# Decoder layer on eight cores: the first tile of x loaded between the halves of the latent weights

## The chip, the cores and the metric

The kernel runs on the 8 cores of one Trainium2 chip. Every core runs the same program on its own half of the tokens of one batch entry, and no core exchanges data with another. The metric is device time of the slowest core, in microseconds.

## The reference, cut to what matters

A decoder layer in fp32 with the norm behind each block: latent attention, cross attention, a gated mixture of experts. The change touches only the first step of the first block and the bias rows of the second:

```python
# x: (512, 512) of one batch entry, H = 16 heads
q   = rms_norm(x @ wq_a, q_a_norm_w) @ wq_b      # latents of 192 columns
ckv = x @ wkv_a                                  # 128 latent columns and 64 of the shared key
c, k_pe = ckv[:, :128], ckv[:, 128:]
kv  = rms_norm(c, kv_a_norm_w) @ wkv_b
# rope on q_pe and k_pe, softmax attention over 512 keys, @ wo
# x1 = layernorm(x + attention)
# cross attention: q = ln(x1 @ Wq + bq), keys and values of a context of 64 rows, with biases bk, bv, ..., bo
```

## The kernel before, in words

The tokens stand in four tiles of 128 (TT = 4); the first two (QT = 2) are the core's own queries, the other two serve as keys only. The latent weights "wa" are 512x384 (AW = 384) and come from memory in two halves of 256 rows, each 384 KB. A tile of x is 256 KB.

Each fp32 operand of a product is split into a rounded part ("hi", made by ScalarE, ACT) and the remainder ("lo", made by VectorE, DVE, or GpSimd, POOL), and a product is three passes: hi by hi, hi by lo, lo by hi. The steps of the opening, with the lines of the profile:

- SyncE (SP) issues the loads in a written order (L292 to L306): wa's first half, its second half, tile 0 of x, tile 1 of x, then after a wait for a GpSimd memset the six bias rows ("rows_raw", L297), then tiles 2 and 3 of x in one transfer, then the first weights of the heads, tables and context. "x_loaded2" is signalled by the bias rows and by the last x transfer; TensorE (PE) waits for both (32).
- PE runs 26 warm-up matmuls of 128 columns (L563), then `turn_x(0)`, `turn_x(1)`, `project_x(0)`, `turn_x(2)`, `turn_x(3)`, `project_x(1)` to `project_x(3)`. `turn_x` (L336) is four transposes. `project_x` (L346, L349, L352) is the three passes of four matmuls over the 512 rows of the weights; it waits at its head for both halves of the rounded weights.
- ACT: `split_wa(0)` and `split_wa(1)` (L672) round the halves of wa; `keep_x(t)` (L610) rounds the turned tile; `root_mean_squares(t)` (squares at L618, root at L623) needs project_x(t); between them stand `split_qk(0)` (L709), the rounding of the bias rows (L823) and `split_qk(1)` (L709).
- DVE: `split_wa` (L903) and `split_x(t)` (L869) make the remainders; `less_means` on the bias row of the queries (a reduction at L1016, a subtraction at L1018, 1x512 each) signals "centred"; `scale(t)` (L875 to L879) multiplies the latents of tile t by the reciprocal root.
- Behind them PE turns the scaled query latents (L380), adds x to the attention output by `seed(0)` (L362), and turns the scaled key latents (L388), which need all four `scale` steps. Everything of the heads follows.

Each engine works its instructions off in the order of the program, so an engine's wait holds what is written behind it. ACT's order around the change before is: split_wa(0), split_wa(1), keep_x(0), keep_x(1), root_mean_squares(0), keep_x(2), keep_x(3), split_qk(0), wait for "centred" of 2, rounding of the bias rows, root_mean_squares(1), split_qk(1), root_mean_squares(2), root_mean_squares(3).

Of the kernel before, what the change touches and what calls it, by code (L numbers as in the profile page):

```python
# [39 lines left out]
X_SCALE = float(HD) ** -0.5  # L40
X_EPS = 1e-06

WARM_UP = 26
BIASES = 6


# [71 lines left out]
def attention_phase(nc, kept, dram):  # L118
# [7 lines left out]
    with ExitStack() as ctx:  # L126
# [81 lines left out]
        def q_bank(j):  # L208
# [3 lines left out]
        latent, value = M[:, 0:NQ], TR[0][:, 0:NQ]  # L212

        s = {n: m.sem(n) for n in (
            "wa_loaded", "small_loaded", "tab_loaded", "x_loaded0", "x_loaded1", "x_loaded2", "wqk_loaded0", "wqk_loaded1",
            "wvo_loaded0", "wvo_loaded1", "wa_more_loaded", "wa_hi_kept", "wa_lo_kept", "set",
            "first_q", "first_kept", "keys_copied",
            "xT_done", "xT_hi_kept", "xT_lo_kept", "qc_done", "squared", "rooted", "inverted", "scaled", "pe_kept",
# [10 lines left out]
        def heads_of(ap):  # L229
            return ap.rearrange("p (h d) -> p h d", d=HD)  # L230
# [24 lines left out]
        @block.sync  # L255
        def _(sp):
            def load_qk(j):

                if j >= 2:
                    sp.wait_ge(s["wqk_lo_kept"], j - 1)  # L260
                sp.dma_start(wqk_raw[:, j % 2, :], dram["wqk"][j]).then_inc(s[f"wqk_loaded{j % 2}"], 16)

            def load_vo(j):
                if j >= 2:
                    sp.wait_ge(s["wvo_lo_kept"], j - 1)
                sp.dma_start(wvo_raw[:, j % 2, :], dram["wvo"][j]).then_inc(s[f"wvo_loaded{j % 2}"], 16)

            def swap(j):

                sp.wait_ge(s["q_kept"], j)  # L270
                if j > 1:
                    sp.wait_ge(s["q_turned"], j)
                else:
                    sp.wait_ge(s["first_q"], 4)
                for e, r in ((0, NOPE), (1, 0)):
                    for a, b in ((r, r + HALF), (r + HALF, r)):
                        sp.dma_start(q_swap[a:a + HALF, e, :], q_raw[b:b + HALF, e, :]).then_inc(s["q_swapped"], 16)

            def load_x(u, tiles):
                sp.dma_start(x_in[:, tiles, :], dram["x"].rearrange("(t p) d -> p t d", p=P)[:, tiles, :])\  # L280
                  .then_inc(s[f"x_loaded{u}"], 16)

            def copy_rotated_keys():

                sp.wait_ge(s["abT_hi_kept"], 5)
                sp.wait_ge(s["abT_lo_kept"], 5)
                for part in (k_hi, k_lo):
                    for e, r in ((0, NOPE), (1, 0)):
                        sp.dma_start(f32(part[r:r + ROPE, 1, e, :]), f32(part[r:r + ROPE, 0, e, :])).then_inc(s["keys_copied"], 16)

            wa = dram["wa"].rearrange("(k p) n -> p k n", p=P)
            sp.dma_start(wa_raw[:, 0:DT // 2, :], wa[:, 0:DT // 2, :]).then_inc(s["wa_loaded"], 16)  # L292
            sp.dma_start(wa_raw[:, DT // 2:, :], wa[:, DT // 2:, :]).then_inc(s["wa_more_loaded"], 16)
            load_x(0, slice(0, 1))
            load_x(1, slice(1, 2))
            sp.wait_ge(s["rows_set"], 1)
            sp.dma_start(rows_raw[0:BIASES, :], dram["xrows"]).then_inc(s["x_loaded2"], 16)  # L297
            load_x(2, slice(2, TT))
            load_qk(0)
            sp.dma_start(norm_w[:, :], dram["norm_w"]).then_inc(s["small_loaded"], 16)  # L300
            load_qk(1)
            sp.dma_start(ktab[:, :, :, :], dram["rope_tok"]).then_inc(s["small_loaded"], 16)
            sp.dma_start(tab[:, :, :, :], dram["rope_T"]).then_inc(s["tab_loaded"], 16)
            for dst, name in ((ctx_in[:, :], "ctx"), (ln_wb[:, :, :], "xln_wb"),
                              (head_mask[:, :, :], "head_mask"), (vmask[:, :, :], "vmask")):
                sp.dma_start(dst, dram[name]).then_inc(s["context_loaded"], 16)  # L306
            load_vo(0)
            wkv = dram["xwkv"].rearrange("(k p) j n -> p k j n", p=P)
            sp.wait_ge(s["xT_done"], TT)
            sp.dma_start(xwkv, wkv[:, :, 0:2, :]).then_inc(s["stage_loaded"], 16)  # L310
            load_qk(2)
            load_qk(3)
            for g in range(2):
                sp.dma_start(v_in[g], wkv[:, :, 2 + g, :]).then_inc(s["v_loaded"], 16)
            load_vo(1)
            swap(1)
            copy_rotated_keys()
            for j in range(2, PAIRS):

                if j + 2 < PAIRS:  # L320
                    load_qk(j + 2)
                swap(j)
                load_vo(j)
                if j == 4:
                    sp.wait_ge(s["kv_done"], 1)
                    sp.dma_start(stage[:, :, :], dram["xwq"].rearrange("(k p) n -> p k n", p=P))\
                      .then_inc(s["stage_loaded"], 16)
            sp.wait_ge(s["xwq_lo_kept"], DT)
            sp.dma_start(stage[:, :, :], dram["xwo"].rearrange("(k p) n -> p k n", p=P)).then_inc(kept["xwo_loaded"], 16)

        @block.tensor
        def _(pe):
            def turn_x(t):
                pe.wait_ge(s[f"x_loaded{min(t, 2)}"], 16 if t < 2 else 32)
                for d in range(DT):
                    mm = pe.transpose(XB[t][:, d * P:(d + 1) * P], x_in[:, t, d * P:(d + 1) * P], ident[:, :])  # L336
                mm.then_inc(s["xT_done"], 1)

            def project_x(t):

                o = 0 if t < QT else QR
                tokens = slice(t * P, (t + 1) * P)
                pe.wait_ge(s["xT_hi_kept"], t + 1)
                pe.wait_ge(s["wa_hi_kept"], 2)
                for d in range(DT):
                    pe.matmul(QC[t][:, o:AW], xT_hi[:, d, tokens], wa_hi[:, d, o:AW], start=d == 0, stop=False)  # L346
                pe.wait_ge(s["wa_lo_kept"], 2)
                for d in range(DT):
                    pe.matmul(QC[t][:, o:AW], xT_hi[:, d, tokens], wa_lo[:, d, o:AW], start=False, stop=False)  # L349
                pe.wait_ge(s["xT_lo_kept"], t + 1)  # L350
                for d in range(DT):
                    mm = pe.matmul(QC[t][:, o:AW], xT_lo[:, d, tokens], wa_hi[:, d, o:AW], start=False,  # L352
                                   stop=d == DT - 1)
                mm.then_inc(s["qc_done"], 1)
# [207 lines left out]
            for _ in range(WARM_UP):  # L562
                pe.matmul(QC[0][:, 0:P], ident[:, :], ident[:, :], start=True, stop=True)  # L563
            turn_x(0)
            turn_x(1)
            project_x(0)
            turn_x(2)
            turn_x(3)
            for t in range(1, TT):
# [37 lines left out]
        def _(act):  # L607
            def keep_x(t):
                act.wait_ge(s["xT_done"], t + 1)
                act.activation(xT_hi[:, :, t * P:(t + 1) * P], XB[t][:, :].rearrange("p (d q) -> p d q", d=DT),  # L610
                               ACT.Copy).then_inc(s["xT_hi_kept"], 1)
# [57 lines left out]
            def split_wa(u):  # L669
                act.wait_ge(s["wa_more_loaded" if u else "wa_loaded"], 16)  # L670
                part = slice(u * DT // 2, (u + 1) * DT // 2)
                act.activation(wa_hi[:, part, :], wa_raw[:, part, :], ACT.Copy).then_inc(s["wa_hi_kept"], 1)  # L672
# [139 lines left out]
            act.activation(warm[:, 0:1], eps_a[:, 0:1], ACT.Sqrt)  # L812
            act.activation(ident_r[:, :], ident[:, :], ACT.Copy).then_inc(s["set"], 1)
            split_wa(0)
            split_wa(1)
            keep_x(0)
            keep_x(1)
            root_mean_squares(0)
            keep_x(2)
# [46 lines left out]
        def _(dve):  # L866
            def split_x(t):
                dve.wait_ge(s["xT_hi_kept"], t + 1)
                dve.tensor_tensor(xT_lo[:, :, t * P:(t + 1) * P], XB[t][:, :].rearrange("p (d q) -> p d q", d=DT),  # L869
                                  f32(xT_hi[:, :, t * P:(t + 1) * P]), ALU.subtract).then_inc(s["xT_lo_kept"], 1)  # L870
# [29 lines left out]
            def split_wa(u):  # L900
                dve.wait_ge(s["wa_hi_kept"], u + 1)
                part = slice(u * DT // 2, (u + 1) * DT // 2)
                dve.tensor_tensor(wa_lo[:, part, :], wa_raw[:, part, :], f32(wa_hi[:, part, :]), ALU.subtract)\  # L903
                   .then_inc(s["wa_lo_kept"], 1)
# [118 lines left out]
            dve.memset(eps_a[:, 2:3], X_EPS).then_inc(s["set"], 1)  # L1023
            dve.memset(q_swap[:, :, :], 0.0).then_inc(s["set"], 1)
            split_wa(0)
            split_wa(1)
            split_x(0)
            split_x(1)
            dve.wait_ge(s["x_loaded2"], 32)
            less_means(heads_of(rows_raw[0:1, :]), mean[0:1, 0:XH], s["centred"], 0)  # L1030
            scale(0)
            split_x(2)
            split_x(3)
            scale(1)
            dve.wait_ge(s["small_loaded"], 32)
            for j in range(2):
# [1132 lines left out]
```

## Time and profile before

| | |
|---|---|
| time, median of 3 runs | 273.26 us (273.02 to 274.19) |
| profiled execution, its time | 274.35 us |
| profiled execution, span of its slowest core (core 2) | 272.5 us |
| spans of the 8 cores | 268.8 to 272.5 us |
| PE busy, share of the span | 91% |
| DVE, ACT, POOL busy | 73%, 59%, 56% |
| mean DMA rate over the span | 107 GB/s |

The time is the span of the slowest core and what lies around it (1.85 us in the profiled execution). PE's busy time counts matmuls whose ends are modelled. The profile is that of core 2; where another core is meant, the row's group says so.

### The profile page before, as it was taken

Reading aid. Unit: us, or ns where it says so; the run is one execution under the profiler, and the core shown is the slowest. Engines: PE = TensorE matmul, PEld = TensorE weight load, DVE = VectorE, ACT = ScalarE, POOL = GpSimd, SP = SyncE. Lnnn points to the kernel's source line nnn. Section 1 sums busy time; section 2 is a strip of 40 time slices with the busy share of each in tenths; the row PEclk is TensorE's granted clock in tenths of the full one; section 3 lists DMA queues with packets and bytes.
Section 4 is the critical chain, followed back from the end, with each engine's and each line's share of the span. In section 5 each row is a group of like instructions: output and inputs, shape, how many; then the busy total and the mean of one; then the engine's idle time right before and its main releaser. Section 6 shows DMA issues by size and latency. Waiting matters only on the chain. (4 is left out here: it accounts for less than half of the span.)

```text
span 272.5 us, 4361 instructions; the slowest of 8 cores (268.8 to 272.5 us)
## 1 busy us (share of the span) xinstructions
PE 246.9 (91%) x1499; PEld 207.3 (76%) x1499; DVE 198.4 (73%) x389; ACT 161.2 (59%) x317; POOL 153.0 (56%) x123
## 2 busy tenths in 40 slices
PE   7898777999998989999989889979899999999991
PEld 7796555769687767888867757846779999999991
DVE  1478766566839889898999754698575999785734
ACT  3288676766755938686857842455675734532442
POOL 3046569339348293797678645329233699863420
PEclk9999797999999999999999999999999999999999
DMA  5899541223105330121200054910029476342002
GB/s 127 256 308 282 163 97 51 51 113 114 54 10 165 146 115 0 35 84 41 78 0 1 0 156 109 318 48 0 0 49 288 156 227 211 106 154 77 4 1 77
DMA packets 15634, 29.10 MB, mean 107 GB/s; under 512 B 2582, under 2 KB 5206, under 8 KB 15612
## 3 DMA queue, kind: packets, MB, share of 16 engines
q1 hardware_dynamic: 15532, 28.69, 34.7%
q8 instruction: 12, 0.20, 0.3%
q0 software_dynamic: 80, 0.13, 0.2%
q14 instruction: 10, 0.08, 0.1%
HBM read 26.85 MB, written 0.52 MB: 100 GB/s over the span
## 5 line engine op out<-in xcount | busy, mean ns | idle before, releaser
L1619 POOL TENSOR_TENSOR gu_lo<-gu_raw,gu_hi 128x512 fp32r<-128x512 f32 (+1 forms) x24 | 31.4, 1333 | 5.7 <-ACT gu_hi L1608 5.7
L1120 POOL TENSOR_TENSOR wvo_lo<-wvo_raw,wvo_hi 128x1280 fp32r<-128x1280 f32 x8 | 23.6, 2949 | 18.7 <-ACT wvo_hi L702 18.7
L713 ACT ACTIVATE X<-X,neg_max 128x512 f32<-128x512 f32 x32 | 21.1, 660 | 16.8 <-DVE neg_max L937 15.5
L1741 PE MATMUL GU<-xT_hi,gu_hi 128*128 128x256 f32 x112 | 28.2, 284 | 0.0
L1741 PE MATMUL GU<-xT_hi,gu_lo 128*128 128x256 f32 x112 | 28.0, 282 | 0.0
L954 DVE TENSOR_TENSOR pT_lo<-TR,pT_hi 128x512 fp32r<-128x512 f32 x32 | 21.9, 684 | 6.6 <-ACT pT_hi L720 6.4
L949 DVE TENSOR_SCALAR probs<-X,inv 128x512 f32<-128x512 f32 x32 | 24.0, 751 | 1.1
L937 DVE TENSOR_REDUCE neg_max<-X 128x1 f32<-128x512 f32 x32 | 21.8, 680 | 1.8 <-PE X L441 1.8
L458 PE MATMUL TR<-ident,probs 128*128 128x128 f32 x128 | 19.9, 279 | 3.1 <-DVE probs L949 1.5
L1741 PEld LDWEIGHTS GU<-xT_hi,gu_hi 128*128 128x128 f32 x112 | 21.4, 191 | 0.7 <-ACT xT_hi L93 0.4
L1741 PEld LDWEIGHTS GU<-xT_hi,gu_lo 128*128 128x128 f32 x112 | 21.4, 191 | 0.3
L2009 POOL TENSOR_TENSOR fh_lo<-h,fh_hi 128x256 fp32r<-128x256 f32 x12 | 9.8, 819 | 20.3 <-DVE fh_hi L1893 20.3
L472 PE MATMUL M<-pT_hi,c_hi 128*128 128x256 f32 x64 | 19.1, 299 | 2.2 <-DVE pT_lo L954 2.2
L720 ACT ACTIVATE pT_hi<-TR 128x512 fp32r<-128x512 f32 x32 | 18.5, 597 | 4.3 <-PE TR L458 4.1
L1115 POOL TENSOR_TENSOR wqk_lo<-wqk_raw,wqk_hi 128x640 fp32r<-128x640 f32 x8 | 13.0, 1624 | 13.6 <-ACT wqk_hi L709 13.6
L458 PEld LDWEIGHTS TR<-ident,probs 128*128 128x128 f32 x128 | 15.4, 143 | 6.9 <-issue 2.9
L1836 ACT ACTIVATE silu<-GU,bias 128x256 f32<-128x256 f32 x16 | 7.5, 474 | 21.5 <-PE GU L1741 21.5
L441 PE MATMUL X<-k_hi,q_hi 128*128 128x512 f32 x32 | 15.8, 495 | 2.6 <-DVE q_lo L897 1.7
L472 PE MATMUL M<-pT_lo,c_hi 128*128 128x256 f32 x64 | 18.0, 282 | 0.0
L472 PE MATMUL M<-pT_hi,c_lo 128*128 128x256 f32 x64 | 18.0, 282 | 0.0
L1741 PE MATMUL GU<-xT_lo,gu_hi 128*128 128x256 f32 x112 | 18.0, 283 | 0.0
L250 POOL TENSOR_TENSOR q_lo<-q_rot,q_hi 128x512 fp32r<-128x512 f32 x7 | 9.0, 1284 | 14.2 <-ACT q_hi L679 14.2
(388 smaller groups left out, 792.2 us busy)
## 6 DMA issues: line engine op xcount, KB each, us to landing
gu_raw<-in_wgu_dram SPq DMA_DIRECT2D x6, 1024.0 KB, 7.2
wvo_raw<-in_wvo_dram SPq DMA_DIRECT2D x8, 640.0 KB, 4.7
dn_raw<-in_wdn_dram SPq DMA_DIRECT2D x6, 512.0 KB, 6.8
wqk_raw<-in_wqk_dram SPq DMA_DIRECT2D x8, 320.0 KB, 7.7
stage<-in_xwkv_dram SPq DMA_DIRECT2D x1, 1024.0 KB, 10.4
stage<-in_xwq_dram SPq DMA_DIRECT2D x1, 1024.0 KB, 8.4
stage<-in_xwo_dram SPq DMA_DIRECT2D x1, 1024.0 KB, 5.7
gu_raw<-in_wsu_dram SPq DMA_DIRECT2D x2, 512.0 KB, 3.8
```

The costliest lines, as they stand in the source:

```text
L441: mm = pe.matmul(S[t][:, :], lhsT, rhs, start=i == 0, stop=i == 2)
L458: mm = pe.transpose(TR[t][:, k * P:(k + 1) * P], probs[:, t, k * P:(k + 1) * P], ident[:, :])
L472: mm = pe.matmul(latent, lhsT, rhs, start=k == 0 and i == 0, stop=k == TT - 1 and i == 2)
L713: act.activation(S[t][:, :], S[t][:, :], ACT.Exp, bias=neg_max[:, n % 2, t:t + 1], scale=1.0, accum_out=total[:, n % 2, t:t + 1]).then_inc ...
L720: act.activation(pT_hi[:, :, t * P:(t + 1) * P], TR[t][:, :].rearrange("p (k q) -> p k q", k=TT), ACT.Copy).then_inc(s["pT_hi_kept"], 1)
L937: dve.tensor_reduce(neg_max[:, n % 2, t:t + 1], S[t][:, :], AX.X, ALU.max, negate=True)\
L949: dve.tensor_scalar(probs[:, t, :], S[t][:, :], inv[:, n % 2, t:t + 1], None, ALU.mult)\
L954: dve.tensor_tensor(pT_lo[:, :, t * P:(t + 1) * P], TR[t][:, :].rearrange("p (k q) -> p k q", k=TT), f32(pT_hi[:, :, t * P:(t + 1) * P]), ...
L1115: pool.tensor_tensor(wqk_lo[:, j % 2, :], wqk_raw[:, j % 2, :], f32(wqk_hi[:, j % 2, :]), ALU.subtract)\
L1120: pool.tensor_tensor(wvo_lo[:, j % 2, :], wvo_raw[:, j % 2, :], f32(wvo_hi[:, j % 2, :]), ALU.subtract)\
L1619: op = pool.tensor_tensor(gu_lo[:, k % 2, d, 0:width(k)], gu_raw[:, k % 2, d, 0:width(k)], f32(gu_hi[:, k % 2, d, 0:width(k)]), ALU.subtract)
L1741: mm = pe.matmul(GU[k % 2 * HT + a][:, u * NQ:(u + 1) * NQ], lhsT, rhs, start=i == 0, stop=i == len(steps) - 1)
```

## The change

SP issues tile 0 of x between the two halves of wa, and the bias rows behind all of x, with a semaphore of their own ("rows_loaded"). PE runs project_x(0) ahead of turn_x(1); inside project_x the wait for the rounded weights stands in the loop, so that the first two matmuls need the first half only. ACT and DVE take tile 0 between the halves of wa. On DVE the wait for the bias rows and `less_means` move from ahead of scale(0) to ahead of scale(1), behind split_x(2) and split_x(3). There are 22 warm-up matmuls in place of 26.

```diff
-WARM_UP = 26
+WARM_UP = 22
...
             sp.dma_start(wa_raw[:, 0:DT // 2, :], wa[:, 0:DT // 2, :]).then_inc(s["wa_loaded"], 16)
+            load_x(0, slice(0, 1))
             sp.dma_start(wa_raw[:, DT // 2:, :], wa[:, DT // 2:, :]).then_inc(s["wa_more_loaded"], 16)
-            load_x(0, slice(0, 1))
             load_x(1, slice(1, 2))
+            load_x(2, slice(2, TT))
             sp.wait_ge(s["rows_set"], 1)
-            sp.dma_start(rows_raw[0:BIASES, :], dram["xrows"]).then_inc(s["x_loaded2"], 16)
-            load_x(2, slice(2, TT))
+            sp.dma_start(rows_raw[0:BIASES, :], dram["xrows"]).then_inc(s["rows_loaded"], 16)
...
-                pe.wait_ge(s[f"x_loaded{min(t, 2)}"], 16 if t < 2 else 32)
+                pe.wait_ge(s[f"x_loaded{min(t, 2)}"], 16)
...
-                pe.wait_ge(s["wa_hi_kept"], 2)
                 for d in range(DT):
+                    pe.wait_ge(s["wa_hi_kept"], 1 + d // (DT // 2))
                     pe.matmul(QC[t][:, o:AW], xT_hi[:, d, tokens], wa_hi[:, d, o:AW], start=d == 0, stop=False)
...
             turn_x(0)
+            project_x(0)
             turn_x(1)
-            project_x(0)
             turn_x(2)
...
             split_wa(0)
+            keep_x(0)
             split_wa(1)
-            keep_x(0)
             keep_x(1)
...
             split_wa(0)
+            split_x(0)
             split_wa(1)
-            split_x(0)
             split_x(1)
-            dve.wait_ge(s["x_loaded2"], 32)
-            less_means(heads_of(rows_raw[0:1, :]), mean[0:1, 0:XH], s["centred"], 0)
             scale(0)
             split_x(2)
             split_x(3)
+            dve.wait_ge(s["rows_loaded"], 16)
+            less_means(heads_of(rows_raw[0:1, :]), mean[0:1, 0:XH], s["centred"], 0)
             scale(1)
```

## Rows read from the trace of the kernel before

**Rows 1.** Cores view: span, mean granted clock of TensorE.
```profile
core 0: 270.9 us, clock 0.993
core 1: 269.2 us, clock 0.994
core 2: 272.5 us, clock 0.986
...
core 6: 268.8 us, clock 0.994
```

**Rows 2.** Timeline, core 2, loads and warm-up: start, duration, engine, line, tiles, [idle before <-releaser].
```profile
2.00 7.75 PE L563 MATMUL X<-ident 128*128 128x128 f32 x52 [2.00 <-PEq L2024]
...
8.70 0.84 ACT L672 ACTIVATE xwq_hi<-qc 128x768 fp32r<-128x768 f32 x1 [2.14 <-DMA qc<-in_wa_dram]
...
9.57 0.96 DVE L903 TENSOR_TENSOR xwq_lo<-qc,xwq_hi 128x768 fp32r<-128x768 f32 x1 [2.03 <-ACT xwq_hi L672]
...
9.99 0.66 PE L336 MATMUL Y<-ident,stage 128*128 128x128 f32 x4 [0.24 <-DMA stage<-in_x_dram]
10.68 0.60 ACT L610 ACTIVATE wvo_hi<-Y 128x512 fp32r<-128x512 f32 x1 [1.14 <-PE Y L336]
```

**Rows 3.** Windows view, core 2: busy (count) by engine, PEclk, DMA share, GB/s.
```profile
8.00:9.75 1.75, 1.75 (x16) 1.56 (x14) 0.18 (x1) 0.84 (x1) 0.00 (x0) 1.00 0.91 270
```

**Rows 4.** Timeline, core 0: the transposes of tile 0 of x.
```profile
10.63 0.60 PE L336 MATMUL Y<-ident,stage 128*128 128x128 f32 x4
```

**Rows 5.** Timeline, core 2: PE's passes on tile 0, the next transposes.
```profile
12.73 0.87 PE L349 MATMUL X<-xwq_lo,wvo_hi 128*128 128x384 f32 x4
...
14.15 0.60 PE L336 MATMUL QK<-ident,stage 128*128 128x128 f32 x4
```

**Rows 6.** Timeline, core 2, DVE: less_means, then split_x(2) and split_x(3).
```profile
13.46 0.66 DVE L1016 TENSOR_REDUCE mean<-rows_raw 1x16 f32<-1x512 f32 x1
...
14.16 0.68 DVE L1018 SCALAR_TENSOR_TENSOR rows_raw<-mean,rows_raw 1x512 f32<-1x512 f32 x1
...
16.18 0.68 DVE L869 TENSOR_TENSOR wvo_lo<-QK,wvo_hi 128x512 fp32r<-128x512 f32 x1
...
16.78 0.68 DVE L869 TENSOR_TENSOR wvo_lo<-M,wvo_hi 128x512 fp32r<-128x512 f32 x1
```

**Rows 7.** Timeline, core 2, ACT: from the squares of tile 0 to the last root.
```profile
14.35 0.33 ACT L618 ACTIVATE sq_junk<-X 128x192 f32<-128x192 f32 x1 [1.52 <-PE X L352]
...
16.85 0.62 ACT L823 ACTIVATE rows<-rows_raw 64x512 fp32r<-64x512 f32 x1
...
17.37 0.31 ACT L618 ACTIVATE sq_junk<-X 128x192 f32<-128x192 f32 x1
...
18.89 0.26 ACT L618 ACTIVATE sq_junk<-TR 128x128 f32<-128x128 f32 x1
...
19.27 0.29 ACT L623 ACTIVATE rms<-ssq,eps_a 128x1 f32<-128x1 f32 x1
...
20.40 0.29 ACT L623 ACTIVATE rms<-ssq,eps_a 128x1 f32<-128x1 f32 x1
```

**Rows 8.** Timeline: the turning of the key latents on core 2, then 0, 1, 6.
```profile
21.33 0.66 PE L388 MATMUL TR<-ident,qc 128*128 128x128 f32 x4
...
21.39 0.66 PE L388 MATMUL TR<-ident,qc 128*128 128x128 f32 x4
...
21.15 0.66 PE L388 MATMUL TR<-ident,qc 128*128 128x128 f32 x4
...
20.65 0.66 PE L388 MATMUL TR<-ident,qc 128*128 128x128 f32 x4
```

**Rows 9.** Windows view, core 2: around its two slow stretches.
```profile
26.00:29.00 3.00, 1.32 (x9) 1.11 (x9) 2.33 (x3) 2.90 (x7) 2.14 (x3) 1.00 1.05 316
29.00:33.00 4.00, 4.00 (x15) 3.04 (x13) 3.06 (x6) 2.03 (x6) 2.15 (x3) 0.57 0.46 153
...
43.00:47.00 4.00, 3.78 (x13) 3.15 (x14) 2.76 (x5) 2.11 (x5) 4.00 (x3) 0.57 0.25 82
```

More of the change, by code:

```diff
@@ L214, in attention_phase @@
         s = {n: m.sem(n) for n in (
-            "wa_loaded", "small_loaded", "tab_loaded", "x_loaded0", "x_loaded1", "x_loaded2", "wqk_loaded0", "wqk_loaded1",
+            "wa_loaded", "small_loaded", "tab_loaded", "x_loaded0", "x_loaded1", "x_loaded2", "rows_loaded", "wqk_loaded0", "wqk_loaded1",
             "wvo_loaded0", "wvo_loaded1", "wa_more_loaded", "wa_hi_kept", "wa_lo_kept", "set",
```

## The prediction

> **What bounds the kernel now.** I read the cores view first, because the time is that of the slowest core. Spans run from 268.8 to 272.5 us, and the mean granted clock of the slowest core is the lowest [rows 1]. Then the timeline of the opening on the slowest core, engine by engine, and for other cores the few lines that fix when their opening ends. The windows view gives the granted clock.
>
> The opening ends, for this purpose, when PE turns the key latents (L388): it needs all four scaled tiles, and the heads follow from it. That is at 21.33 us on core 2 [rows 8]. Does a delay there reach the end? Cores 6 and 1 turn the key latents at 20.65 and 21.15, and their spans are 268.8 and 269.2 [rows 1, 8]: 0.5 us later at the start, 0.4 later at the end. So I pass a delay on in full. No load is waited for behind the opening that would swallow it, since what the heads wait for next is made by the engines themselves.
>
> Where does 21.33 come from? ACT's last root starts at 20.40 and L388 follows 0.93 later [rows 7, 8]. ACT's last two roots start 1.13 apart, though squares and root of one key tile need only 0.38 between them [rows 7]: there ACT waits for PE's products. So the opening now runs at PE's pace, from the landing of x and wa on.
>
> **Part 1: loads, warm-up, tile 0.** The transposes of tile 0 start at 9.99 on core 2, where PE had been waiting a little for the load, and at 10.63 on core 0 [rows 2, 4], where the row shows no wait: there the warm-up was still running. x's first tile now lands ahead of wa's second half, so the warm-up decides everywhere. Four matmuls less: in the last 1.75 us of the warm-up 16 records passed, two to a matmul, so 0.22 us each and 0.87 for four [rows 3]; by the mean over the whole warm-up, 7.75 / 26, it would be 1.19 [rows 2]. The late ones are those that run at the full clock, so I take 0.87. On core 2 the warm-up ends at 9.75, transposes overlap its end by some 0.16, and tile 0 is turned from 8.72; on core 0 from 9.76.
>
> What this buys is small, since the second half of wa is late now. It lands where tile 0 landed, the bytes ahead of it being the same: about 9.98 in place of about 8.68 on core 2 [rows 2]. ACT takes tile 0 0.69 after the transposes start, is free 0.50 later (a 0.60 instruction whose successor starts 0.10 before its end, as 16.85 + 0.62 against 17.37 [rows 7]), then rounds the half. DVE starts 0.87 behind ACT and needs 0.96 [rows 2]. Call W the time at which both remainders of wa stand: on core 2 the landing decides, W = 9.98 + 0.87 + 0.96 = 11.8; on core 0 ACT's queue decides, W = 9.76 + 0.69 + 0.50 + 0.87 + 0.96 = 12.8. The first hi pass lies before W and costs nothing on the path. The waits inside the loop of matmuls add 12 checks of a semaphore that has mostly passed: 0 to 0.05 us each as a bound, none of it on the path, since PE has over 2 us of slack from here (part 2).
>
> **Part 2: tile 1 and the bias rows.** Behind W, PE does two passes of tile 0 before turn_x(1): 12.73 to 14.15, 1.42 us [rows 5]. Add 0.69 + 0.50 for turning and keeping tile 1, and ACT's squares of tile 0 start at S = W + 2.61; they started at 14.35 [rows 7]. That is 14.4 on core 2. So far the change is neutral there.
>
> Now the moved step. Before, DVE did less_means from 13.46 to 14.84, while ACT and DVE waited for PE's product [rows 6, 7]: hidden. After, DVE has scale(0), which needs the root of tile 0, then split_x(2), split_x(3), and only then less_means. Counting from S: split_x(2) at S + 1.83 (16.18 - 14.35), split_x(3) 0.60 later, the reduction 0.60 after that (S + 3.03), the subtraction 0.70 later, its end at + 0.68: S + 4.41 [rows 6, 7]. The rows' own load is 12 KB behind 512 KB of x that had landed by 13.46, so it does not bind.
>
> ACT waits for this in the middle of its order. Its rounding of the rows starts at S + 4.44, root_mean_squares(1) 0.52 later at S + 4.96. From there to the squares of tile 2 1.52 (17.37 to 18.89, with the rounding of the head weights between), 0.38 to their root, 0.19 to the next squares, 0.38 to the last root: S + 7.43 [rows 7]. PE's products are ready: before, the last product was there at about 20.0 (the last root at 20.40 less 0.38), 5.9 us behind turn_x(2) at 14.15 [rows 5, 7]; now turn_x(1) at S - 1.2 is followed by one tile's turning more (0.4), so the last product comes at about S + 5.1, some 2 us before ACT takes it. The stall is now ACT's, held by DVE. GpSimd's remainder of the second head weights is 2 us later too, with its reader far away.
>
> The last root then starts at W + 10.04, and L388 0.93 behind it: on core 2 at 22.8 against 21.33, **+1.5 us**; on core 0 at 23.8 against 21.39, **+2.4 us** [rows 8]. The other six cores, with warm-ups ending between these, come to about +2. Spans: core 2 272.5 + 1.5 = 274.0, core 0 270.9 + 2.4 = 273.3 [rows 1]. In the profiled execution, whose time was 274.35, that gives 275.85. That execution lay 1.1 above the median of 273.26, and which core is slowest changes with the clock, so against the median I add between 1.5 and 2.4: I take 1.8, nearer to core 2's figure because the slowest core carries the time. **275.1 us.**
>
> **The clock.** Core 2's row shows full clock (2.4 GHz) at 26 to 29, with PE busy 1.32 of 3.00 us, and a mean of 0.57 in the next four microseconds, so half clock (1.2 GHz) for most of it; again at 43 to 47 [rows 9]. Core 0 and core 1 part by 0.24 at L388 and by 1.7 at the end; a stretch at the low level is worth about 1.4 us, and core 2's second one 1.6 more than core 0 [rows 1, 8]. The change puts a new gap of about 1.7 us on PE, between the end of project_x(3) and the scaled query latents. The Trainium skill (TensorE: Matmul & The Clock Gate, Part 1) says that the array drops to half clock after an idle stretch and comes back with sustained work. The trace agrees as far as rows 9 go; by that rule the new gap can cost a further stretch, which is the second rival below, and without it the sum stands.
>
> **Rivals.**
> *A low-clock stretch more* on the slowest core, after the new gap or in the opening, where PE now idles in several pieces: 275.1 + 1.4 = 276.5. For it: two like gaps did it on core 2. Against: core 1 went through the same first gap with no loss to see in its span. 0.17.
> *Mostly covered:* the slack behind the opening takes up a third or more of the delay, or the slowest core is spared one stretch that it had: 273.26 + 1.8 - 1.4 = 273.7, within 0.5%. For it: spans of the same program differ by 3.7 us. Against: cores 6 and 1 pass the delay on. 0.16.
> *Faster:* the moved opening shifts PE's gaps against the clock so that no core meets a low stretch. Core 2 had two, worth 1.4 + 1.6 = 3.0; with the delay of 1.5 the time is 273.26 - 3.0 + 1.5 = 271.8. It decides once the slowest core is spared 2.9 us. Against: all eight cores would have to be spared. 0.05.
> *It doesn't do what it says:* if PE set the pace as before, turn_x(1) would start project_x(1) between 0.4 us earlier (core 2) and 0.6 later: 272.9 to 273.9, no change. This needs less_means off ACT's path, against the written order. 0.05.
> *The forecast* holds 0.57, its own range 274.2 to 276.0.
>
> **How the numbers follow.** A difference of 0.5%, 1.37 us, is about what a measurement of this kernel can tell from none. Slower than 274.6: most of the forecast (0.52) and the first rival (0.17), 0.69. Within: the rest of the forecast, the second and fourth, 0.26. Faster: 0.05. The range for 8 in 10 goes from 273.6 to 276.7, leaving out half of the rival of the clock, and the faster one.
>
> **What the profile of the changed kernel would show.** L672's second instance at about 10 us or later; L610's first ahead of it. L1016 at about S + 3.0 (17.4 on core 2) in place of 13.46. L823 at 18.9 in place of 16.85, with idle time before it put down to DVE's L1018. No wait of ACT for PE at L352's last product. PE idle 1.5 to 2 us ahead of L380. L388 at 22.8 to 23.8. If L823 doesn't wait for L1018, the price of part 2 is wrong; if L388 is later as said and the end is not, the passing on is wrong; if cores show clocks far from 0.99, the rivals decide.

## The result and the profile after

The changed kernel is slower: 277.41 us median (276.09 to 278.54) against 273.20, a ratio of 1.014 (95% interval 1.0113 to 1.0168). Beside the last experiments, on their chip, it was 277.27 against 273.98, 1.0125 (1.0093 to 1.0157). The forecast was 275.1 with a range to 276.7: the sign was right, the forecast change less than half of the one measured first (1.8 against 4.2 us; 3.3 in the second timing), and the time lies outside the range of 273.6 to 276.7. Three executions in a slower state, with longer spans at a lower clock (292.1 us of the mean moved alone, 288.8 of the rounding later, 277.27 of the kernel before), are left out of the ratios.

The cores view of the changed kernel, which answers to [rows 1]:

```profile
core 0: 272.5 us, clock 0.982
core 1: 272.3 us, clock 0.987
core 2: 274.2 us, clock 0.980
core 3: 274.4 us, clock 0.978
core 4: 272.3 us, clock 0.980
core 5: 276.0 us, clock 0.980
core 6: 272.6 us, clock 0.978
core 7: 272.3 us, clock 0.981
```

Five cores stand within 0.3 us of 272.4; before, five stood at 268.8 to 269.2. And no core has a mean clock above 0.987, where before seven of eight had 0.992 or more. The mean of the eight spans went from 269.9 to 273.3. So there are two things to find: what every core lost, and why the clock fell on all of them. The profiled execution took 277.76 us.

The opening of core 1, a core that kept the full clock up to 22 us, by its timeline (start, duration, engine, line). It answers to [rows 2, 5, 6, 7, 8]:

```profile
2.00 6.93 PE L563 MATMUL X<-ident 128*128 128x128 f32 x44 [2.00 <-PEq L2024]
...
8.76 0.60 PE L336 MATMUL Y<-ident,stage 128*128 128x128 f32 x4
9.40 0.60 ACT L610 ACTIVATE wvo_hi<-Y 128x512 fp32r<-128x512 f32 x1 [3.58 <-PE Y L336]
9.89 0.84 ACT L672 ACTIVATE xwq_hi<-qc 128x768 fp32r<-128x768 f32 x1
...
11.77 0.98 PE L349 MATMUL X<-xwq_lo,wvo_hi 128*128 128x384 f32 x4 [0.37 <-DVE xwq_lo L903]
...
14.42 0.32 ACT L618 ACTIVATE sq_junk<-X 128x192 f32<-128x192 f32 x1
...
16.25 0.68 DVE L869 TENSOR_TENSOR wvo_lo<-QK,wvo_hi 128x512 fp32r<-128x512 f32 x1
...
17.11 1.56 POOL L1115 TENSOR_TENSOR wqk_lo<-wqk_raw,wqk_hi 128x640 fp32r<-128x640 f32 x1 [13.24 <-ACT wqk_hi L709]
...
17.44 0.66 DVE L1016 TENSOR_REDUCE mean<-rows_raw 1x16 f32<-1x512 f32 x1
...
18.14 1.07 DVE L1018 SCALAR_TENSOR_TENSOR rows_raw<-mean,rows_raw 1x512 f32<-1x512 f32 x1
...
19.24 0.63 ACT L823 ACTIVATE rows<-rows_raw 64x512 fp32r<-64x512 f32 x1 [2.22 <-DVE rows_raw L1018]
19.78 0.30 ACT L618 ACTIVATE sq_junk<-X 128x192 f32<-128x192 f32 x1
...
21.73 0.44 PE L380 MATMUL QK<-ident,qc 128*128 128x128 f32 x2 [2.11 <-DVE qc L879]
...
22.25 0.29 ACT L623 ACTIVATE rms<-ssq,eps_a 128x1 f32<-128x1 f32 x1
...
23.29 1.07 PE L388 MATMUL TR<-ident,qc 128*128 128x128 f32 x4
```

ACT stands still for 2.22 us until DVE's L1018 has run, and behind that PE stands still for 2.11 us until DVE has scaled the queries. The key latents are turned at 23.29; before, on this core, at 21.15 [rows 8]. How far does this delay go? The reciprocals of the softmax (L942) are good marks, since both kernels run the same ones. Core 1 before, at three of them:

```profile
31.17 0.14 DVE L942 RECIPROCAL inv<-total 128x1 f32<-128x1 f32 x1
...
40.77 0.16 DVE L942 RECIPROCAL inv<-total 128x1 f32<-128x1 f32 x1 [0.72 <-ACT X L713]
...
147.46 0.16 DVE L942 RECIPROCAL inv<-total 128x1 f32<-128x1 f32 x1 [0.16 <-ACT X L713]
```

The same three on core 1 of the changed kernel:

```profile
33.48 0.14 DVE L942 RECIPROCAL inv<-total 128x1 f32<-128x1 f32 x1
...
43.74 0.16 DVE L942 RECIPROCAL inv<-total 128x1 f32<-128x1 f32 x1 [0.79 <-ACT X L713]
...
150.46 0.17 DVE L942 RECIPROCAL inv<-total 128x1 f32<-128x1 f32 x1 [0.17 <-ACT X L713]
```

2.14 us late at the key latents, 2.31, 2.97, then 3.00, and the span is 3.1 longer. What the opening loses nothing gives back, and a further 0.9 is lost between 23 and 44 us, of it 0.7 between the first two marks. The windows view of core 1 of the changed kernel shows the place (last columns: granted clock, DMA share, GB/s):

```profile
13.00:22.00 9.00, 6.89 (x53) 6.64 (x52) 5.41 (x16) 5.75 (x20) 2.09 (x2) 1.00 1.01 316
22.00:30.00 8.00, 7.92 (x36) 6.42 (x34) 6.02 (x16) 5.55 (x12) 4.93 (x5) 0.57 0.86 255
```

After PE's gap the granted clock is the low one (1.2 GHz) for most of 22 to 30, and full again at the first mark; before, this core kept 2.4 GHz from 2 to 266 us. How a loss at 22 to 30 comes to show only between the marks at 33 and 44 was not traced; that it belongs to the low stretch rests on the comparison of cores further below. Seven of the eight cores show a low stretch that begins between 21 and 25. Cores 3 and 5 have one in the opening too, at 12 to 17. Core 5, the slowest, is the one core without the stretch at 22 to 30, and has two more later; its rows:

```profile
12.00:16.00 4.00, 3.77 (x15) 3.68 (x16) 0.17 (x1) 0.18 (x1) 0.00 (x0) 0.57 0.88 264
...
33.00:37.00 4.00, 4.00 (x15) 3.12 (x14) 3.10 (x6) 1.95 (x5) 1.88 (x3) 0.57 0.09 38
46.00:50.00 4.00, 3.13 (x10) 2.53 (x10) 2.69 (x5) 2.11 (x6) 4.00 (x3) 0.58 0.28 82
```

### The profile page after: what moved, and what is told of

Same layout as the page of the kernel before. It is cut to its first block and busy times, and to the rows that moved or that the text cites. A ratio compares the mean times of both kernels' runs of the same rounds, so it can differ in the third digit from the quotient of the medians.

```text
span 276.0 us, 4345 instructions; the slowest of 8 cores (272.3 to 276.0 us)
## 1 busy us (share of the span) xinstructions
PE 248.0 (90%) x1491; PEld 207.9 (75%) x1491; DVE 198.7 (72%) x389; ACT 161.2 (58%) x317; POOL 152.7 (55%) x123
## 5 line engine op out<-in xcount | busy, mean ns | idle before, releaser
L954 DVE TENSOR_TENSOR pT_lo<-TR,pT_hi 128x512 fp32r<-128x512 f32 x32 | 21.9, 683 | 6.4 <-ACT pT_hi L720 6.2
L1115 POOL TENSOR_TENSOR wqk_lo<-wqk_raw,wqk_hi 128x640 fp32r<-128x640 f32 x8 | 13.0, 1620 | 17.9 <-ACT wqk_hi L709 17.9
L1741 PEld LDWEIGHTS GU<-xT_hi,gu_hi 128*128 128x128 f32 x112 | 21.4, 191 | 0.7 <-ACT xT_hi L93 0.4
L1741 PEld LDWEIGHTS GU<-xT_hi,gu_lo 128*128 128x128 f32 x112 | 21.4, 191 | 0.3
L1836 ACT ACTIVATE silu<-GU,bias 128x256 f32<-128x256 f32 x16 | 7.5, 474 | 21.5 <-PE GU L1741 21.5
```

The costliest lines, as they stand in the source:

```text
L954: dve.tensor_tensor(pT_lo[:, :, t * P:(t + 1) * P], TR[t][:, :].rearrange("p (k q) -> p k q", k=TT), f32(pT_hi[:, :, t * P:(t + 1) * P]), ...
L1741: mm = pe.matmul(GU[k % 2 * HT + a][:, u * NQ:(u + 1) * NQ], lhsT, rhs, start=i == 0, stop=i == len(steps) - 1)
```

## The experiments

All were timed beside the kernel before on the same chip. The table takes, from one profile each, the mean over the eight cores of L388's start, the number of cores with a low clock in each place, and the largest span. "Low past 41" counts cores at the low clock anywhere from 41 to 52 us; the low clock at the very end of every kernel (265 us and later) is left out, and so is a second stretch at 36 to 41, which 12 of the cores with one from 21 to 26 had.

| kernel | ratio to before (95%) | L388, mean | low 11-16 | low from 21-26 | low from 28-35, none from 21-26 | low past 41 | largest span |
|---|---|---|---|---|---|---|---|
| before | 1 | 21.03 | 0 | 0 | 2 | 2 | 272.5 |
| changed | 1.0140 (1.0113-1.0168) | 23.95 | 2 | 7 | 1 | 1 | 276.0 |
| changed, again | 1.0125 (1.0093-1.0157) | 23.75 | 1 | 7 | 1 | 0 | 275.2 |
| changed, mean put back | 1.0032 (1.0008-1.0056) | 22.23 | 2 | 0 | 1 | 2 | 272.8 |
| before, mean moved alone | 1.0107 (1.0067-1.0147) | 23.48 | 0 | 3 | 5 | 2 | 275.0 |
| changed, rounding later | 1.0008 (0.9987-1.0028) | 22.53 | 4 | 0 | 3 | 1 | 272.8 |
| changed, one gap filled | 1.0111 (1.0070-1.0152) | 24.11 | 2 | 0 | 7 | 1 | 275.1 |
| changed, both gaps filled | 1.0177 (1.0148-1.0206) | 24.03 | 3 | 0 | 0 | 7 | 276.2 |
| before, gap of the scores filled | 1.0055 (1.0035-1.0076) | 21.43 | 0 | 0 | 0 | 6 | 273.8 |
| changed, 26 warm-ups | 1.0128 (1.0103-1.0152) | 24.96 | 0 | 8 | 0 | 0 | 275.4 |
| before, 22 warm-ups | 1.0010 (0.9991-1.0028) | 21.87 | 3 | 0 | 5 | 1 | 272.7 |
| mean put back, 26 warm-ups | 1.0076 (1.0051-1.0101) | 22.93 | 0 | 0 | 8 | 4 | 273.8 |
| turn_x(1) inside, 22 warm-ups | 0.9963 (0.9938-0.9988) | 21.01 | 0 | 0 | 3 | 1 | 271.6 |
| turn_x(1) inside, 26 warm-ups | 0.9999 (0.9987-1.0012) | 21.92 | 0 | 0 | 2 | 1 | 272.4 |

**One part undone: the mean put back.** Every other part of the change stays.

```diff
             split_x(1)
+            dve.wait_ge(s["rows_loaded"], 16)
+            less_means(heads_of(rows_raw[0:1, :]), mean[0:1, 0:XH], s["centred"], 0)
             scale(0)
             split_x(2)
             split_x(3)
-            dve.wait_ge(s["rows_loaded"], 16)
-            less_means(heads_of(rows_raw[0:1, :]), mean[0:1, 0:XH], s["centred"], 0)
             scale(1)
```

> The changed kernel with one part undone: the mean of the bias row is taken on DVE ahead of scale(0) again. Theory 1 (the moved mean holds ACT's roots, and the gap this opens on PE brings the low clock): ACT's rounding of the bias rows comes right behind the head weights, PE's gap ahead of the query latents falls from about 2.1 us to under 0.5, the key latents are turned at 21.2 to 21.8, no core shows a granted clock of 0.5 at 22 to 30, and the time falls back to 273.0 to 274.2. Rival (the loads, the 22 warm-up matmuls and the order around tile 0 cost the time): the key latents come early, but the time stays at 276 or above. A core or two may still show a low clock at 13 to 16.

274.51 against 274.09. Core 1 of this kernel, by its timeline:

```profile
17.43 0.62 ACT L823 ACTIVATE rows<-rows_raw 64x512 fp32r<-64x512 f32 x1
...
20.37 0.38 PE L380 MATMUL QK<-ident,qc 128*128 128x128 f32 x2
...
20.57 0.28 ACT L618 ACTIVATE sq_junk<-TR 128x128 f32<-128x128 f32 x1 [0.42 <-PE TR L352]
```

ACT waits for PE again, no longer for DVE, the gap on PE is gone, and no core has a low clock between 16 and 28. Theory 1 holds. Time and opening are above what was expected (274.2, and 21.2 to 21.8 at L388). Two cores had the low clock at 12 to 16 and came to 23.1; the other six came to 21.9 in the mean, still 0.9 behind the kernel before. That is what the rest of the change costs: PE's second pass of tile 0, the first that needs wa's remainder, starts hardly earlier (12.33 against 12.43, mean of these six and of the eight before), and ACT's squares of tile 0 come 2.6 us after it instead of 1.6: ACT keeps tile 1 ahead of them, and turn_x(1) now stands behind project_x(0).

**That part alone: the mean moved in the kernel before.**

```diff
             split_x(1)
-            dve.wait_ge(s["x_loaded2"], 32)
-            less_means(heads_of(rows_raw[0:1, :]), mean[0:1, 0:XH], s["centred"], 0)
             scale(0)
             split_x(2)
             split_x(3)
+            dve.wait_ge(s["x_loaded2"], 32)
+            less_means(heads_of(rows_raw[0:1, :]), mean[0:1, 0:XH], s["centred"], 0)
             scale(1)
```

> The kernel before with one part of the change alone: the mean of the bias row moved from ahead of scale(0) to ahead of scale(1). Theory 1: ACT's last root is late by about 1.4 us, so the key latents are turned at 22.2 to 22.8 in place of 20.65 to 21.4, PE has a gap of 1.3 us or more ahead of the query latents, several cores show the low clock between 22 and 30, and the time is 275.0 to 276.5. Rival: within 0.7 of the kernel before.

276.78 against 274.09, 1.0107. Core 2, by its timeline:

```profile
18.84 0.63 ACT L823 ACTIVATE rows<-rows_raw 64x512 fp32r<-64x512 f32 x1 [2.22 <-DVE rows_raw L1018]
...
21.32 0.44 PE L380 MATMUL QK<-ident,qc 128*128 128x128 f32 x2 [1.70 <-DVE qc L879]
```

The same stall of 2.22 us, with PE idle 1.70 instead of 2.11. Time and opening are beyond what was expected: 276.8 against at most 276.5, and L388 at 22.8 to 24.4 (the last on cores whose clock fell before it) against 22.2 to 22.8. The clock fell at 22 on three cores and from 30 to 32 on the other five. The times of the two complementary parts add up: 1.07% and 0.32% make 1.39%, and the whole change measured 1.40% and 1.25%. In part that is chance, since the openings do not: 2.45 and 1.20 us at L388 against 2.92.

**ACT's wait or DVE's work?** The rounding of the bias rows, with its wait, moved on ACT behind `keep_query_latents()`; DVE's order stays as changed.

```diff
             split_qk(0)
-            act.wait_ge(s["centred"], 2)
-            act.activation(rows[:, :], rows_raw[:, :], ACT.Copy).then_inc(s["rows_kept"], 1)
             root_mean_squares(1)
...
             keep_query_latents()
+            act.wait_ge(s["centred"], 2)
+            act.activation(rows[:, :], rows_raw[:, :], ACT.Copy).then_inc(s["rows_kept"], 1)
```

> The changed kernel with ACT's rounding of the bias rows, and its wait, moved behind the rounding of the query latents. DVE's order stays as changed: the mean still stands ahead of scale(1). If it is ACT's wait in front of the roots that costs: ACT does root_mean_squares(1) to (3) at PE's pace, key latents at 21.4 to 22.4, PE's gap ahead of L380 under 0.5, no low clock at 22 to 30, time 273.8 to 275.0. If DVE's 1.4 us for the mean ahead of scale(1) is the cost by itself: key latents at 23 or later, 276 or above.

274.08 against 273.98: no difference from the kernel before, although DVE still does the mean ahead of scale(1) and four cores had the low clock at 12 to 16. PE's gap ahead of L380 is under 0.5 on all cores. On the four without the early low clock L388 comes at 21.5 to 22.5, as with the mean put back (21.4 to 22.4). It is ACT's wait in front of the roots that costs, and DVE's 1.4 to 1.8 us of work there are nearly free.

**PE's gap filled**, ACT's stall left as it is.

```diff
             for t in range(1, TT):
                 project_x(t)
+            for _ in range(8):
+                pe.matmul(Y[1][:, 0:P], ident[:, :], ident[:, :], start=True, stop=True)
             turn_query_latents()
```

> The changed kernel with eight idle matmuls of 128 columns (0.22 us each) behind project_x(3), in PE's gap ahead of the query latents. ACT's stall stays as it is. If the low clock behind the gap is worth time of its own: the key latents are turned as late as in the changed kernel (23.3 to 24), fewer than half of the cores show a low clock at 22 to 30, and the time is 275.0 to 276.2. If the low clock costs nothing there, since the stretch waits for other engines anyway: 277 to 277.8 with the clock high.

276.66, 1.0111, above the 275.0 to 276.2 that was expected if the low clock costs time of its own. The clock stays high from 22 to 29 on all eight cores, so the gap is what brought it down there. But the gain is small and within the intervals, and now seven cores show the low clock a few microseconds later. Core 1, windows view and a line of its timeline:

```profile
22.00:30.00 8.00, 6.56 (x43) 5.14 (x41) 7.01 (x20) 6.91 (x18) 6.02 (x6) 1.00 0.77 243
31.00:35.00 4.00, 3.95 (x12) 3.05 (x12) 1.74 (x3) 2.21 (x6) 2.34 (x4) 0.57 0.14 57
...
31.05 0.73 PE L441 MATMUL X<-k_hi,q_hi 128*128 128x512 f32 x1 [1.68 <-DVE q_lo L899]
```

The gap ahead of the first scores, 1.68 us of waiting for DVE's remainder of the queries, is as long in the kernel before; here the low clock comes behind it.

**Both gaps filled**, and **the gap of the scores filled in the kernel before.**

```diff
             seed(1)
+            for _ in range(7):
+                pe.matmul(S[0][:, 0:P], ident[:, :], ident[:, :], start=True, stop=True)
             for t in range(QT):
                 scores(0, t)
```

> The changed kernel with idle matmuls in both gaps of PE: eight behind project_x(3) as before, and seven more ahead of the first scores (the gap of 1.7 us in which PE waits for DVE's remainder of the first queries). ACT's stall stays. Theory (the time beyond the late opening is what PE loses at the low clock): no core shows a low clock between 22 and 34, key latents at 23.3 to 24 apart from cores with a low clock at 13 to 16, and the time is that of the kernel before plus the 2.2 us of the opening less what the kernel before itself loses at the low clock: 274.5 to 275.8, clearly under the 276.7 with one gap filled. Rival (a low clock in these light stretches costs little): 276.5 or above though the clock is full.

> The kernel before with nothing but seven idle matmuls of 128 columns ahead of the first scores. If the low clock that some cores show from 28 to 32 and from 41 to 46 sets the slowest core: the stretch at 28 to 32 is gone, and the time falls by 0.5 to 1.5 us (to 272.3 to 273.5). If the low stretch costs nothing, or the matmuls get in the way of the scores: within 0.3, or slower by 0.3.

Both expectations failed: 279.26 (1.0177) and 275.53 (1.0055), slower instead of faster. No core was at the low clock between 17 and 41, as meant. Two things came instead. First, a low stretch came between 42 and 52, on seven and six cores. Core 1 with both gaps filled:

```profile
30.00:34.00 4.00, 3.93 (x24) 3.16 (x23) 2.94 (x5) 2.88 (x8) 3.01 (x4) 1.00 0.75 215
44.00:52.00 8.00, 6.07 (x20) 4.80 (x20) 4.85 (x9) 3.85 (x9) 6.27 (x4) 0.57 0.13 41
```

Second, the copies of the swapped queries landed later. GpSimd's step that waits for them, on core 1, first with the gap of the scores filled:

```profile
37.67 1.29 POOL L240 TENSOR_TENSOR q_swap<-q_swap,tab 128x512 f32<-128x512 f32 x1 [3.71 <-DMA q_swap<-q_raw]
```

and in the kernel before:

```profile
36.14 1.27 POOL L240 TENSOR_TENSOR q_swap<-q_swap,tab 128x512 f32<-128x512 f32 x1 [2.44 <-DMA q_swap<-q_raw]
```

All eight cores of both filled kernels waited 3.4 to 4.2 us there, and all eight before 2.4 to 2.6. That adds 1.2 us without any low clock: the two cores of the kernel with only the gap of the scores filled that kept full clock ran 249.3 us behind L388 instead of 248.05. On core 1 the first of the copies was issued at 32.62 against 32.37, as much later as its opening ended, and the slowest then took 3.1 us to land against 2.2. Why they took longer was not settled. So these two kernels don't give the price of the low clock by themselves, only that it comes back elsewhere.

**The warm-up.** The changed kernel with 26 matmuls; the kernel before with 22; the mean put back with 26. In each the only further edit is the constant.

> The changed kernel with 26 warm-up matmuls. If the warm-up sets when tile 0 is turned: that comes 0.9 us later than with 22 and the key latents too. If the shorter warm-up is what brings the low clock at 13 to 16 on some cores, no core shows it here, and the slowest core gains 1 to 2 us: 276.0 to 277.0 in all. If not: 277.5 to 278.5, slower by the 0.9.

> The kernel before with 22 warm-up matmuls and nothing else. Tile 0 lands at about 10 on most cores, so PE idles some 1 us longer ahead of it. If a shorter warm-up alone brings the low clock at 12 to 16: some cores show it, their key latents 1.5 us later, and the time is 0.3 to 1.5 us above the kernel before. If the broken-up passes on tile 0 are needed too: no core shows it, and the time is within 0.5 of before.

> The changed kernel with the mean put back ahead of scale(0) and with 26 warm-up matmuls. Tile 0 is turned 0.9 us later than with 22, key latents at 22.2 to 23.0, no core with a low clock at 12 to 16. If those cores made the slowest core with 22: 274.0 to 274.8, no slower than with 22 in spite of the later start. If the low clock there is harmless: 275.0 to 275.6, slower by the 0.9.

The first measured 277.25 (1.0128), the second 273.90 (1.0010), the third 275.72 (1.0076). All three show one thing clearly: the low clock at 12 to 16 goes with the shorter warm-up. Over all profiles it stands on 17 of 64 cores with 22 matmuls and on none of 48 with 26, and also on three cores of the kernel before with nothing but that constant changed. It costs its core 1.2 to 1.7 us of opening: in the kernel before with 22 matmuls, L388 at 22.5 to 23.3 in place of 20.9 to 22.1. The times did not follow as expected, though. With 26 matmuls the changed kernel gained nothing (276.0 to 277.0 was expected), and the kernel before lost nothing with 22 (0.3 to 1.5 us were). With the mean put back, 26 matmuls were 1.2 us slower than 22, near what was expected of a harmless early low clock. The early low clock was not harmless to its cores; but the opening was 1 us later on the others, and all eight cores met the low clock at 30 to 34. How much of the 1.2 us each of the two makes was not separated.

**A better order.** The mean ahead of split_x(1), and turn_x(1) behind the first pass of project_x(0), where PE waits for wa's remainder; with 22 and with 26 warm-up matmuls.

```diff
+                if t == 0:
+                    turn_x(1)
                 pe.wait_ge(s["wa_lo_kept"], 2)
...
             project_x(0)
-            turn_x(1)
...
             split_wa(1)
+            dve.wait_ge(s["rows_loaded"], 16)
+            less_means(heads_of(rows_raw[0:1, :]), mean[0:1, 0:XH], s["centred"], 0)
             split_x(1)
             scale(0)
```

> The changed kernel with the mean of the bias row ahead of split_x(1), and turn_x(1) put behind the first pass of project_x(0), where PE waits for the remainder of wa. 22 warm-up matmuls. Key latents at 20.6 to 21.6, some 0.5 us earlier than with the mean put back alone (21.4 to 22.4), no stall of ACT. If the loads between the halves can buy anything, it is here: 272.8 to 274.0. Cores with a low clock at 13 to 16 would be 1 to 2 us later.

> The same with 26 warm-up matmuls. Tile 0 is turned 0.9 us later, so the key latents come at 21.3 to 22.3, and no core shows a low clock at 13 to 16: 273.3 to 274.3. If the warm-up did not matter to the clock, it is slower than with 22 by 0.5 or more.

With 22: 273.33 against 274.25, 0.9963 (0.9938 to 0.9988), the fastest kernel here, if barely. With 26: 274.20, no difference from the kernel before and 0.9 slower than with 22. Neither has an early low clock. In the profile of the first, L388 comes at 20.5 to 21.6, mean 21.01, as early as before (21.03) and not earlier, so the gain of 0.9 us isn't accounted for by the opening; it stays open where it comes from.

**The changed kernel again**, unaltered, on the chip of the last group.

> The changed kernel itself, beside the others on their chip: 277.0 to 278.2, a ratio of 1.011 to 1.017, key latents at 23.2 to 24 on cores without a low clock at 12 to 16 and at 25 or later on those with it, and a low clock between 22 and 30 on most cores.

277.27, as expected. One core without an early low clock turned its key latents at 24.1 and kept the high clock until 31, and the core with an early one came at 24.8, not at 25 or later.

## Why the prediction was wrong

**Part 1, the warm-up and tile 0: right in kind, and W was too early on the core that carried the sum.** Four matmuls less turned tile 0 at 8.76 on core 1, and W = 8.76 + 3.02 = 11.78 by the chain of the prediction; measured 11.77. On core 2 the warm-up lasted to 9.62, so ACT's order decided there and not the landing: W was 12.46, not 11.8, and S 15.11, not 14.4, so the part that was called neutral on this core cost it 0.8. Over the six cores without an early low clock S came 0.5 later than before. The length of the warm-up differs from core to core (6.5 to 7.6 us in this execution for the same 22 matmuls, up to 8.1 in others), and the prediction took it from one execution, core by core. On core 0 the forecast of 23.8 for L388 (measured 23.62) was luck: W came 0.6 earlier than forecast, which made up for what part 2 was short. The first hi pass and the waits in the loop cost nothing that shows: the first pass of tile 1 takes 0.81 us up to the second on core 1, against 0.79 before.

**Part 2, the moved mean: the mechanism was right, its size 0.4 short.** From S = 14.42 on core 1, split_x(2) came at S + 1.83, the reduction at S + 3.02, as forecast. The subtraction then took 1.07 in place of 0.68 [rows 6], ended at S + 4.79 instead of S + 4.41, and everything behind it was 0.4 later: the last root at S + 7.83 instead of 7.43. ACT waited for L1018, PE for the scaled queries (2.11 against 1.7 forecast). L388 was 2.1 to 2.6 later on the six cores without an early low clock, 2.4 in the mean (0.5 up to S, 1.9 behind it); the forecast was 1.5 and 2.4 on the two cores it worked out and 1.8 in the sum.

**Passing on in full: right.** 2.31 late at 31 us, 3.00 at 147, the difference being the clock's. In all profiles, the 28 cores without a low clock behind L388 have spans of L388 + 247.8 to 248.2, but for the filled gaps of the scores. The mark fails where the low clock begins before L388: with the mean moved alone, core 0 was 2.97 behind core 1 of the kernel before at L388 and only 2.12 at the first reciprocal.

**The step that failed is the one on the clock; the opening was undersized beside it.** The prediction named PE's new gap, saw two like gaps bring the low clock on core 2, and left it out of the sum as a rival of 0.17 on one core, "core 1 went through the same first gap with no loss". In fact the low clock followed the gap on seven of eight cores. A second new one stood in the opening of two. The rival had named the opening too, for PE's idle pieces there; that the removed warm-up matmuls might have held the clock was not considered, and the runs with 22 and 26 show that it goes with them.

By the two profiles the mean core lost 3.4 us: 2.4 of opening where the forecast had 1.8, 0.5 by the early low stretches (23.95 against 23.44 at L388), and 0.5 behind L388. So the clock, put at nothing, cost the mean core 1.0, and the opening was 0.6 short. For the slowest core: the opening by the mean of the six cores, 23.44 against its own 21.33 before, is 2.1, and its early low stretch 1.6, together the 3.75 by which L388 (25.08) is behind. Both slowest cores have two low stretches behind it, 250.9 and 251.2. The spans differ by 3.5 us. So on the slowest core of this profile the new gap's stretch cost nothing, as it didn't come; what it had beyond the forecast was the early stretch and the longer opening.

The price was taken flat as 1.4. From the profiles, against the 248.05 without: a single stretch that begins at 27 to 33 costs 1.6 us (20 cores, 1.3 to 1.9), one at 41 to 47 alone 1.5 (5 cores), and the longer one at 22 to 30 only 0.9 (8 cores). A further one at 36 to 41 behind that cost 0 to 0.3 (5 cores), and a single one at 34 to 37 nothing (1 core). One at 12 to 16 costs its core 1.2 to 1.7 at L388. Why the prices differ so was not tested.

The array drops to half clock after an idle stretch, says the Trainium skill (TensorE: Matmul & The Clock Gate, Part 1); the trace agrees in kind, 2.11 us idle ahead of the low clock at 22 to 30 on core 1, and no low clock there on any core with the gap filled. The same page of the Trainium skill puts the penalty at about the throttled time times the lost share (section Terms). Core 1's row gives 8 x 0.43 x 2 = 6.9 us at the low clock, so an estimate of 3.4 us by that; measured, 0.9. Core 5's row at 33 to 37 gives 3.4 us and so an estimate of 1.7; single stretches there measured 1.6. So the rule fits the one place and is nearly four times too high in the other.

**What stays open.** Why the low clock comes on one core and not on another with the same gap. In the twelve kernels whose gap of the scores was not filled, a low stretch began between 21 and 36 us on 12 of 23 cores whose L388 came by 21.6, on 2 of 12 with L388 between 21.6 and 22.3, and on 49 of 61 with a later one. The time since the start seems to matter, and not in one direction; no experiment separated it from the gap. So a delay here can cost more than its own length, by an amount that could not be computed from one profile.

## What to carry to other kernels

When a small job is moved on the engine that makes it, look up which engine waits for it and what is queued behind that wait: the mean of one row, 1.4 us, held three roots on another engine. An order with slack on its own engine can lack it on the reader's; here moving the reader cured it. And before pricing a new gap on TensorE, count the low-clock stretches on all cores, since the time is that of the slowest of eight cores, here one with three such stretches; filling a gap with idle matmuls may only move them. A stretch's price has to be read from cores with and without it in the same place.

## What the runs showed of the hardware

- The 1x512 subtraction (L1018) took 0.68 us on all cores of the seven kernels in which GpSimd's 1.56 us remainder of the head weights (L1115) did not overlap it (before and mean put back among them), and 1.05 to 1.07 on all cores of the other seven, where that remainder had started about 1.03 earlier (changed, mean moved alone). On core 1 it ended at 19.21, 0.54 behind GpSimd's end at 18.67. The Trainium skill (SBUF — State Buffer, "SBUF: two separate sides") says that VectorE with two inputs from SBUF and GpSimd take a shared port in turn, the later one blocked until the first is done; the trace agrees, with no run that moved GpSimd's step alone.
- Idle matmuls kept the clock up where they stood, and the low clock came some 8 us later (one gap filled: from 22 to 24, then from 30 to 33) or 14 (gap of the scores filled: from 28 to 30, then from 43 to 45).
- A low-clock stretch is worth between nothing and 1.6 us by its place: 1.6 at 27 to 36 and 1.5 at 41 to 47 for some 3.4 us, 0.9 at 22 to 30 for twice that, and 0 to 0.3 at 36 to 41 behind such a one. Only one core had a single stretch at 34 to 37; it lost nothing.
